# Last rows normalised on another engine, a slab turned inside a half product, and the selection moved within an expert

## The edit

ScalarE normalises the rows of the last two tiles, with a shift (minus mean times scale) that VectorE computes. The low parts of the last tile's rows are made on VectorE after the masks, and no longer on GpSimd. The token numbers of the listing operand are written earlier, into another buffer. TensorE's order of the router product of tile 6 and of the turn of the last rows is exchanged, and the number and size of dummy matmuls are changed. Slots of the first expert are reduced straight to integers. The weight cuts of the first expert are spread between its evictions. Slab 3 is turned after one piece of the first half gate product. In every expert with a successor the comparisons for the next expert stand between the two steps of the first piece's activation.

```diff
--- before.py
+++ after.py
@@ -194,7 +194,6 @@
         last_raw = view(keys_region, 6144, 512, F16, "p (l d) -> p l d", l=2)
 
         g_diff, g_ahead = (view(query_region, 512 * n, 512, F32, "p (t a b) -> p t a b", t=QT, a=E) for n in range(2))
-        tok_w = view(work, 11264, QT * E * 5 // 2, BF16, "p (t e c) -> p t e c", t=QT, e=E)
         slot = view(work, 11424, QT * E, F32, "p (t e) -> p t e", t=QT)
         masks = view(query_region, 1024, (QT + 1) * E // 2, F16)
         mask = masks[:, 0:QT * E].rearrange("p (t e) -> p t e", t=QT)
@@ -215,13 +214,14 @@
 
         scratch = sb("scratch", [P, P])
         bias_hl = sb("bias_hl", [P, 2, D], F16)
+        tok_w = bias_hl[:, :, :].rearrange("p n d -> p (n d)")[:, 0:QT * E * 5].bitcast(BF16).rearrange("p (t e c) -> p t e c", t=QT, e=E)
         bias_one = sb("bias_one", [P, P], F16)
         q_now = [view(work, 9728, 512, F16, "p (h q) -> p h q", h=HQ), bias_hl[:, :, :].rearrange("p n (h q) -> p (n h) q", h=HQ // 2)]
         bv_col = sb("bv_col", [P, DK])
         wr_raw = sb("wr_raw", [P, DK, E])
         wr_hl = sb("wr_hl", [P, 2, DK, E], F16)
         wr_centred = sb("wr_centred", [P, 2, DK, E], F16)
-        logit_scale = sb("logit_scale", [P, 1])
+        logit_scale, row_shift = (sb(n, [P, 1]) for n in ("logit_scale", "row_shift"))
         temp = sb("temp", [P, 1])
         r_temp = sb("r_temp", [P, 1])
         row_scales = sb("row_scales", [P, 5 * H])
@@ -305,7 +305,7 @@
         q_cleared = sem("q_cleared")
         q_now_ready, pool_passed = (sem(n) for n in ("q_now_ready", "pool_passed"))
         logits_full = sem("logits_full")
-        wr_centring, raw_hi, raw_cut, ranked = (sem(n) for n in ("wr_centring", "raw_hi", "raw_cut", "ranked"))
+        wr_centring, raw_hi, raw_cut, ranked, row_scaled = (sem(n) for n in ("wr_centring", "raw_hi", "raw_cut", "ranked", "row_scaled"))
 
         gate_exp, dist_ready = sem("gate_exp"), sem("dist_ready")
         mask_ready, count_full, n_ready = sem("mask_ready"), sem("count_full"), sem("n_ready")
@@ -823,7 +823,6 @@
             raw_low(0)
             raw_low(1)
             early_members(own)
-            rows_low(QT - 1)
 
 
             def gather(i, par):
@@ -1022,6 +1021,10 @@
             def normalise_rows(j):
                 act.wait_ge(norm_ready, 2 * j + 2)
                 nc.scalar.activation(x1_norm, x1, ACT.Identity, bias=x1_mean[:, 0:1], scale=x1_scale[:, 0:1]).then_inc(x1_normed, 1)
+
+            def normalise_last(j):
+                act.wait_ge(row_scaled, j - QT + 3)
+                nc.scalar.activation(x1_norm, x1, ACT.Identity, bias=row_shift[:, 0:1], scale=ln_rstd[:, 0:1]).then_inc(x1_normed, 1)
 
             def cut_rows(j):
                 act.wait_ge(x1_normed, j + 1)
@@ -1097,6 +1100,7 @@
                 if half:
                     ins.then_inc(w_hi[0], 1)
 
+            normalise_last(QT - 2)
             cut_rows(QT - 2)
             exp_logits(0, GATED[0], bank(LOGIT_BANKS[0]), r_temp[:, 0:1])
             for g in range(DK):
@@ -1120,8 +1124,9 @@
                 nc.scalar.activation(tok_T[:, DK * l:DK * l + DK, (QT - 1) * P:QT * P], bank(X1_BANKS[l]).rearrange("p (k t) -> p k t", k=DK),
                                      ACT.Copy).then_inc(x1T_out, 1)
             exp_logits(1, slice(QT - 2, QT - 1), bank(LOGIT_BANKS[1]), r_temp[:, 0:1])
-            act.wait_ge(norm_ready, 2 * (QT - 2) + 1)
+            act.wait_ge(row_scaled, 2)
             exp_logits(2, slice(QT - 1, QT), bank(LOGIT_BANKS[2]), logit_scale[:, 0:1])
+            normalise_last(QT - 1)
             cut_rows(QT - 1)
             cut_weights(0, 0, 1)
             act.wait_ge(dist_ready, 2)
@@ -1489,8 +1494,15 @@
                 nc.vector.tensor_tensor(mask[:, GATED[n], :], zone, best, ALU.add).then_inc(mask_ready, 1)
 
             var, y, t = ln_a[:, 0:1], ln_rstd[:, 0:1], ln_b[:, 0:1]
+
+            def row_scale_and_shift():
+                nc.vector.scalar_tensor_tensor(row_shift[:, :], ln1_mv[:, 0:1], -1.0, y, ALU.mult, ALU.mult).then_inc(row_scaled, 1)
+
             dve.wait_ge(const_ready, 9)
             dve.wait_ge(q_now_ready, 4 * QT)
+            nc.vector.memset(masks[:, QT * E:QT * E + E], 0.0)
+            own.mark(nc.vector.tensor_copy(tok_w[:, :, :, 0], tokens(token[:, 1, :])))
+            own.mark(nc.vector.tensor_copy(tok_w[:, :, :, 1], tokens(token[:, 2, :])))
             own.link(nc.vector.tensor_copy(slot_now[:, :], token[:, 2, :]))
             nc.vector.tensor_scalar(ident, column[:, :], slot_now[:, 0:1], None, ALU.is_equal).then_inc(ident_ready, 1)
             dve.wait_ge(x1_added, QT - 1)
@@ -1499,7 +1511,7 @@
             own.link(nc.vector.bn_aggr(ln1_mv[:, :], ln1_stats[:, 0, :]))
             own.link(nc.vector.tensor_scalar(var, ln1_mv[:, 1:2], LN_EPS, None, ALU.add))
             rsqrt(own, var, y, t)
-            nc.vector.tensor_scalar(x1_norm, x1, ln1_mv[:, 0:1], y, ALU.subtract, ALU.mult).then_inc(x1_normed, 1)
+            row_scale_and_shift()
             for g in range(DK):
                 dve.wait_ge(probs_turned[0], g + 1)
                 nc.vector.tensor_scalar(last_T[0][:, 512 * g:512 * g + 512], bank(PROB_BANKS[0][g]), SUBNORMAL, None, ALU.mult).then_inc(probsT_out[0], 1)
@@ -1519,18 +1531,16 @@
             own.link(nc.vector.bn_aggr(ln1_mv[:, :], ln1_stats[:, :, :].rearrange("p n s -> p (n s)")))
             own.link(nc.vector.tensor_scalar(var, ln1_mv[:, 1:2], LN_EPS, None, ALU.add))
             rsqrt(own, var, y, t)
-            nc.vector.tensor_tensor(logit_scale[:, :], y, r_temp[:, :], ALU.mult).then_inc(norm_ready, 1)
+            own.mark(nc.vector.tensor_tensor(logit_scale[:, :], y, r_temp[:, :], ALU.mult))
+            own.after(own.n)
+            row_scale_and_shift()
             nc.vector.tensor_reduce(g_rank[:, GATED[0], :], g_ahead[:, GATED[0]], AX.X, ALU.add).then_inc(ranked, 1)
-            dve.wait_ge(x1_cut, QT - 1)
-            nc.vector.tensor_scalar(x1_norm, x1, ln1_mv[:, 0:1], y, ALU.subtract, ALU.mult).then_inc(x1_normed, 1)
-            nc.vector.memset(masks[:, QT * E:QT * E + E], 0.0)
             closeness(1)
             compare(1)
             count_nearer(1)
             rank(1)
             members(1)
-            own.mark(nc.vector.tensor_copy(tok_w[:, :, :, 0], tokens(token[:, 1, :])))
-            own.mark(nc.vector.tensor_copy(tok_w[:, :, :, 1], tokens(token[:, 2, :])))
+            rows_low(QT - 1)
             dve.wait_ge(count_full, 1)
             place, count = bank(1)[:, 0:QT * E].rearrange("p (t e) -> p t e", t=QT), bank(1)[:, QT * E:QT * E + E]
             own.link(nc.vector.tensor_tensor(g_tmp[:, :, :], place, tokens(token[:, 0, :]), ALU.subtract))
@@ -1540,8 +1550,10 @@
                 nc.vector.tensor_scalar(select[:, t, :], slot_row[:, :], slot[:, t, 0:1], None, ALU.is_equal).then_inc(select_ready, 1)
             nc.vector.tensor_reduce(n_max[:, :], count, AX.X, ALU.max).then_inc(n_ready, 1)
             dve.wait_ge(list_full, 1)
-            own.link(nc.vector.tensor_reduce(slot_tok_f[:, :], psum[:, 4:4 + DK, 0:2], AX.X, ALU.add))
-            nc.vector.tensor_copy(slot_tok[0][:, :], slot_tok_f[:, :]).then_inc(slots_ready, 1)
+            with nc.allow_low_precision("whole numbers below 1024"):
+                nc.vector.tensor_reduce(slot_tok[0][:, :], psum[:, 4:4 + DK, 0:2], AX.X, ALU.add).then_inc(slots_ready, 1)
+            dve.wait_ge(w_hi[0], 1)
+            cut_columns(0, slice(0, P)).then_inc(first_cut, 1)
             dve.wait_ge(gate_exp, 5)
             own.mark(nc.vector.tensor_tensor(g_fb[:, :, :], g_fb[:, :, :], g_best[:, :, :], ALU.mult))
             own.link(nc.vector.tensor_tensor(g_w[:, :, :], g_w[:, :, :], g_zone[:, :, :], ALU.mult))
@@ -1554,16 +1566,17 @@
             own.link(nc.vector.tensor_tensor(g_tmp[:, :, :], g_w[:, :, :], tok_w[:, :, :, 2], ALU.subtract))
             own.link(nc.vector.tensor_copy(tok_w[:, :, :, 3], g_tmp[:, :, :]))
             nc.vector.tensor_tensor(tok_w[:, :, :, 4], g_tmp[:, :, :], tok_w[:, :, :, 3], ALU.subtract).then_inc(first_weights_listed, 1)
-            for m in range(2):
-                dve.wait_ge(w_hi[m], 1)
-                for n in range(2):
-                    cut_columns(m, slice(n * P, n * P + P)).then_inc(first_cut, 1)
             dve.wait_ge(first_weights_listed, 2)
             nc.vector.tensor_reduce(slot_w[0][:, :], bank(3)[:, 0:3 * DK].rearrange("p (s c) -> p s c", c=3), AX.X, ALU.add).then_inc(first_weights_listed, 1)
             for t in range(DK):
                 dve.wait_ge(rows_turned[1], t + 1)
                 nc.vector.tensor_copy(x_sel_T[0][:, t, DK:2 * DK, :].rearrange("p k t -> p (k t)"), bank(5 + 2 * (t % 2))
                                       ).then_inc(rows_out[1], 1)
+                if t == 0:
+                    dve.wait_ge(w_hi[1], 1)
+                if t < DK - 1:
+                    m, n = ((0, 1), (1, 0), (1, 1))[t]
```

(21 more changed lines are left out.)

## The program it belongs to

```python
x = x + attention(layernorm(x), ctx)              # x: 2 x 512 x 512
y = layernorm(x)
inh = sigmoid(y @ Wr / temperature)               # 1024 tokens x 8 experts
in_zone = (inh >= LOWER) & (inh <= UPPER)
distance = abs(inh - CENTER)
weights = exp(-distance / 0.1) * in_zone
fb_w = exp(-distance / 0.3) * top2_mask           # normalised; used where no expert is in the zone
weights = where(no_expert, fb_w, weights)         # then divided by their sum
h = silu(y @ Wg[e]) * (y @ Wu[e])
out = x + sum_e weights[:, e] * (h @ Wd[e])
```

## Where the time went without the edit

| what | value |
|---|---|
| median of 3 runs | 734.25 us (729.81 to 736.99) |
| profiled execution | 732.51 us, span 730.7 us |
| granted TensorE clock, mean | 0.984 |
| busy: TensorE, VectorE, ScalarE, GpSimd | 85%, 78%, 63%, 55% |
| granted clock, 442 to 458 us and 458 to 469 us | 0.84 and 0.84 |
| granted clock, 469 to 478 us and 478 to 488 us | 1.00 and 1.00 |

### Profiler output for the unedited kernel

The page is one execution under the profiler, slowest core; times in us unless marked ns, Lnnn a source line. Parts: engine busy times, 40 slices in busy tenths (PEclk is TensorE's granted clock), DMA queues, the critical chain, the costliest instruction groups (busy, mean ns, idle before and its releaser), DMA issues.

```text
span 730.7 us, 15785 instructions
## 1 busy us (share of the span) xinstructions
PE 624.0 (85%) x5302; PEld 326.3 (45%) x5302; DVE 568.9 (78%) x926; ACT 461.5 (63%) x557; POOL 404.9 (55%) x456
## 2 busy tenths in 40 slices
PE   6999999766767777687777778689999999999995
PEld 3444444233434434343434346355555555555543
DVE  4997778999999999999999999874736447374430
ACT  6344359689878989898989897333444334353421
POOL 5254456545677878787877875415433454334503
PEclk9999999899999999999999998999999999999999
DMA  7777766999989999999999999258696977978624
GB/s 251 197 149 169 173 144 123 166 181 191 184 162 190 192 186 195 190 185 193 185 199 186 198 176 181 74 187 216 173 252 142 245 191 206 251 134 240 135 35 58
DMA packets 318516, 129.42 MB, mean 177 GB/s; under 512 B 293508, under 2 KB 293508, under 8 KB 318472
## 3 DMA queue, kind: packets, MB, share of 16 engines
q1 hardware_dynamic: 311296, 112.64, 72.1%
q0 software_dynamic: 7168, 16.26, 11.0%
q10 hardware_dynamic: 8, 0.01, 0.0%
HBM read 44.33 MB, written 12.06 MB: 77 GB/s over the span
## 4 chain that ended last, share of the span: by engine, by line
PE 51%; issue 13%; DVE 12%; DMA 8%; SPq 8%; ACT 3%; POOL 2%; ACTq 0%; DVEq 0%; POOLq 0%
PE psum L1655 46%; DMA work<-work 8%; DVE spare L1395 6%; DVE spare L1386 3%; SPq L483 3%; SPq L481 3%; ACT work L1062 3%; PE psum L1826 2%; SPq L450 1%; PE psum L1660 1%; PE psum L1975 1%; POOL work L672 1%; POOL out_dram L847 1%; PE psum L1785 1%; DMA work<-x_rows,slot_tok 1%
## 5 line engine op out<-in xcount | busy, mean ns | idle before, releaser
L1062 ACT ACTIVATE work<-spare,exp_bias 128x2048 uint8<-128x2048 f32 (+1 forms) x127 | 253.1, 1994 | 33.2 <-POOL exp_bias L678 21.5
L1395 DVE TENSOR_SCALAR_CACHE_REDUCE spare<-psum,q_step_now 128x1024 f32<-128x1024 f32 x128 | 162.5, 1275 | 2.9 <-PE psum L1826 2.8
L672 POOL CAST work<-work 128x2048 int16<-128x2048 uint8 x70 | 132.4, 1892 | 41.0 <-DMA work<-work 38.5
L1386 DVE TENSOR_SCALAR_CACHE_REDUCE spare<-psum,q_step_now 128x2048 f32<-128x2048 f32 x64 | 150.3, 2349 | 1.0 <-PE psum L1826 0.9
L1826 PE MATMUL psum<-keys_region,work 128*128 128x512 f16 x256 | 75.3, 397 | 44.1 <-DVE spare L1395 25.9
L835 POOL DMA_INDIRECT work<-x_rows,slot_tok x32 | 50.8, 1587 | 86.0 <-DVE slot_w L1587 71.9
L1826 PE MATMUL psum<-keys_region,bias_hl 128*128 128x512 f16 x256 | 71.0, 383 | 29.7 <-DVE spare L1395 22.9
L847 POOL DMA_INDIRECT out_dram<-keys_region,slot_tok x32 | 51.7, 1616 | 76.0 <-ACT keys_region L1155 69.2
L1655 PE MATMUL psum<-work,spare 128*128 128x480 f16 (+1 forms) x396 | 79.2, 360 | 0.9 <-DVE work L1565 0.9
L1785 PEld LDWEIGHTS psum<-values_region,work 128*128 128x128 f16 x2016 | 65.7, 96 | 31.8 <-POOL work L672 18.0
L1655 PE MATMUL psum<-work,keys_region 128*128 128x480 f16 x384 | 78.9, 366 | 0.0
(11 more groups left out here) (250 smaller groups left out, 1026.8 us busy)
## 6 DMA issues: line engine op xcount, KB each, us to landing
spare<-in_L_ffn_Wd_dram SPq DMA_DIRECT2D x8, 1024.0 KB, 15.5
spare<-in_L_ffn_Wg_dram SPq DMA_DIRECT2D x7, 1024.0 KB
spare<-in_L_ffn_Wu_dram SPq DMA_DIRECT2D x7, 1024.0 KB, 11.6
work<-in_ctx_dram SPq DMA_DIRECT2D x3, 1024.0 KB, 5.8
work<-work SPq DMA_TRANSPOSE x174, 3.7
token_region<-in_L_xattn_Wkv_dram SPq DMA_DIRECT2D x2, 1024.0 KB, 6.3
resid<-in_x_dram SPq DMA_DIRECT2D x2, 1024.0 KB, 8.6
out_dram<-work SPq DMA_DIRECT2D x8, 256.0 KB, 2.6
```

The lines of the kernel that those rows point to most:

```text
L672: nc.gpsimd.tensor_copy(p_T_int[h % 4], pair_bytes[h % 4]).then_inc(unpacked, 1)
L1062: nc.scalar.activation(p_out, scores, ACT.Exp, bias=exp_bias[:, h % 4:h % 4 + 1], scale=-1.0, accum_out=p_sum[:, h:h + 1]).then_inc(exp_do ...
L1386: nc.vector.tensor_scalar(staged[h % 4], psum[:, at:at + 4, :].rearrange("p b k -> p (b k)"), q_step_now[:, h:h + 1], None, ALU.mult, ALU.min,
L1395: nc.vector.tensor_scalar(staged[h % 4][:, 1024 * c:1024 * c + 1024], psum[:, at:at + 2, :].rearrange("p b k -> p (b k)"), q_step_now[:, h ...
```

## Expected

VectorE's chain of small steps was taken to bound most of the stretch between attention and the first expert, then the gather, then TensorE. Terms of 0.8 + 0.3 + 0.9 - 0.1 + 0.4 + 0.2 + 0.6 + 0.65 gave 3.75 us: 730.5 us, range 726 to 735.

## On the chip

Change in run time: -0.4%.

| | before | after |
|---|---|---|
| median | 731.49 us, 22 runs (728.14 to 736.99) | 727.74 us, 22 runs (725.37 to 731.56) |
| ratio | | 0.996, 95% interval 0.9946 to 0.9974 |
| profiled execution | 732.51 us | 731.33 us |
| granted clock, mean | 0.984 | 0.977 |

Both kernels were timed in 22 runs each; the median of before given at the start was of three. The kernel became faster by 0.4%, 1.9 to 4.0 us by the interval. The profiled execution after lies at the slow end of its 22 runs, 3.6 us above their median, so the spans of the two traces differ by only 1.1 us. What sets this execution apart is a main finding.

The account below looks back on a forecast made before the run.

Parts of the forecast that it names:

- The mask and list chain: From the last projection to the first expert's token list: fewer, shorter VectorE steps and a faster list save 1.7 us.
- the 0.4 of the forecast: In the first expert's token list: with half-size dummies between its matmuls, the list ends 0.4 us earlier.
- The first expert: In the first expert: a shorter wait for the fourth slab and no wait for the next selection save 1.25 us.
- The two waits on TensorE: In the first expert: the 0.87 us wait for the fourth slab shrinks by 0.6, the 0.68 us selection wait goes (0.65).
- The front: Behind attention: VectorE evicts 1.6 us earlier, but ScalarE normalises ahead of its own evictions; 0.8 us counted as gain.
- The dummies: Before the count: six more should shrink TensorE's 3 us pause and the 0.58 clock after it; no gain counted.
- The way to a slower kernel: Fourteen dummies at half clock hold the count back 2.5 us, and the last rows' late store holds the gather: 736 us.

## Looking back

### Why the prediction was right in its total and wrong in its first step

The forecast was a gain of 3.75 us out of the stretch between attention and the second expert, and from the 734.25 us of the first three runs it made 730.5 us. Measured were 731.49 us before and 727.74 us after, a ratio of 0.996 (0.9946 to 0.9974), which is 1.9 to 4.0 us. The total came out, with one term without the gain that it was given. That the medians differ by exactly 3.75 us is luck: the ratio gives 2.9 us. The 730.5 us was 2.8 us high because the first three runs before were.

**Main cause.** The gain is made in two places. First, VectorE's chain of small steps from the last projection to the first expert's token list: 13.32 us before, 11.36 after, and 11.36 to 11.43 in every trace that leaves it alone. Second, the first expert, from the turn of its third slab to the second expert's products: 13.49 us before, 12.15 after. With that part alone undone the ratio to before went from 0.996 to 0.9984, about 1.75 us, with intervals that overlap; undone in a kernel without the wait at the front it went from 0.9942 to 0.9977, 2.6 us, with intervals that do not.

**The mask and list chain, forecast 1.7 us, measured 1.96.** This step was right. The timelines show it as 0.27 us for a normalisation less on VectorE and a shift more, 1.00 for a comparison that no longer meets GpSimd (1.28 us before, 0.28 after), 0.37 for a faster list and 0.20 for one reduction instead of two. With the subtraction put back on GpSimd the chain took 0.5 us more, because a 128x16 step went from 0.17 to 0.69 us. With the larger dummies put back it took 0.4 us more, the 0.4 of the forecast. The other pieces were not undone alone. The timings can't resolve these two; the traces can.

**The first expert, forecast 1.25 us, 1.34 by the traces from the third slab's turn on, about 1.75 and 2.6 by the ratios.** The two waits on TensorE were sized well: 0.87 us became 0.40, and 0.68 went. What was missing is that the row of four weight cuts on VectorE stood beside the gather instructions of GpSimd. The timeline of the kernel before, VectorE's cuts and two of the gathers:

```profile
469.54 2.50 DVE L1454 SCALAR_TENSOR_TENSOR spare<-spare 128x512 f16<-128x512 f32 x4
...
469.59 1.49 POOL L835 DMA_INDIRECT work<-x_rows,slot_tok  x1 [0.30 <-issue]
471.38 1.49 POOL L835 DMA_INDIRECT work<-x_rows,slot_tok  x1 [0.30 <-issue]
```

In the kernel after the same gathers take 0.96 and 0.95 us, which brings the last gather instruction 1.06 us forward. With the cuts put back in one row they took 1.49 and 1.48 us again, in another such run only one did. Little of this reached the end, as the turn of the third slab shows, TensorE before and then after:

```profile
475.42 0.61 PE L1890 MATMUL psum<-query_region,work 128*128 128x128 f16 x8 [1.42 <-DMA work<-x_rows,slot_tok]
```

```profile
475.76 0.61 PE L1903 MATMUL psum<-query_region,work 128*128 128x128 f16 x8 [0.94 <-ACT work L1171]
```

Before, the turn waited for the gathered rows and came 7.38 us after the first gather began; with the old order in the kernel after, 7.49 and 7.08. In the five traces with the new order it waited for an eviction instead and came 6.74 to 8.08 us after it. So the shorter gathers are not shown to be the reason why the times moved by more than the forecast. In the pair with the one-tensor shift, where one gather instruction was lengthened, they can have given 0.34 us at most (7.08 against 6.74). What the rest of the 1.75 and 2.6 us is stays open.

**The front, forecast 0.8 us faster, in the profile 1.5 us slower.** This is the step that failed. It said that without the 2.14 us normalisation on VectorE the evictions there start 1.6 us earlier. But the long normalisation was long because a cast on GpSimd had begun 0.04 us ahead of it; in the kernel before:

```profile
444.50 1.89 POOL L672 CAST work<-work 128x2048 int16<-128x2048 uint8 x1 [1.62 <-DMA work<-work]
```

The new shift, a 128x1 operation with two tensors in SBUF, has the same trouble: 1.55 us. ScalarE, which now waits for the shift and normalises before it evicts, started the last head's evictions 3.68 us after the last exponential (3.11 before). The projection behind them on TensorE ran at a granted clock of 0.50 and took 2.72 us (1.73 before, 1.47 at full clock). These two, 0.57 and 0.99 us, are the loss of the front stage, which runs from the last exponential to the first addition of the last projection and took 9.36 us before and 10.87 after. Written with the scale as a per-partition scalar, the shift took 0.21 us beside the same cast, this stage fell from 10.87 to 8.43 us, and the kernel took 726.14 us. The page SBUF — State Buffer of the Trainium skill says under "Who interferes with whom" that a VectorE instruction with two SBUF inputs contends with a GpSimd instruction that reads SBUF, and one with at most one such input, outside the two-port modes, does not. The trace of the shift agrees: 1.55 against 0.21 us. The form alone is not a safe rule: the normalisation itself has one SBUF tensor and two per-partition scalars, over 512 columns, and took 2.14 us beside the cast against 0.54 without it. Whether it ran in such a mode no run here shows.

**It does not happen in every execution.** Shift and cast start within 0.4 us of each other in most of the traces. In two runs with the same code at this place the shift began before the cast (by 0.18 and 0.99 us) and took 0.16 us. VectorE and GpSimd in the first of them, where only the dummies were put back:

```profile
443.51 0.16 DVE L1499 SCALAR_TENSOR_TENSOR row_shift<-ln_mv,ln_rstd 128x1 f32<-128x1 f32 x1
...
443.69 1.89 POOL L672 CAST work<-work 128x2048 int16<-128x2048 uint8 x1 [1.57 <-DMA work<-work]
```

The front stage then took 7.8 us, against 10.87 us in the two where the cast was first. With the normalisation itself back on VectorE it came 0.17 us ahead of the cast and took 0.55 us, the stage took 8.01 us, and that kernel's median, 727.93 us, is no different. So moving the normalisation to ScalarE gains 0.2 us in the traces where VectorE is first, loses 1.5 us where the cast is, and was worth nothing measurable in the times. That the slow order makes the upper part of the kernel's 725.37 to 731.56 us is likely, since the kernel with the one-tensor shift stayed within 725.69 to 727.17 in six runs; but only profiled executions show the order, and in a kernel with that shift and the old expert part three of twelve runs took over 730 us all the same. How the kernel before divides between the orders is open too.

**The dummies.** The forecast said that the pause of 3 us and the half clock behind it should shrink. The pause did (2.99 to 0.29 us). The granted clock from 464 to 466 us was 1.00 instead of 0.58 in the profiled pair, but 0.50 to 0.55 in four of the five other traces with fourteen dummies, and what decides it is open. The half clock counts even where it falls on dummies, as needed matmuls queue behind them: twelve dummies behind the token list took 2.75 us at full clock and 4.44 to 5.28 us in the four other traces with the new expert part, where the clock was 0.50 for most of them, and the stage from the first gather to the second expert was 18.89 to 19.81 us long just as they released the first slab's turn earlier or later. In the profiled execution after they ran at full clock, but TensorE then idled 1.22 us ahead of the weight list, as a weight cut of 0.68 us now stands in front of the weights on VectorE (0.54 us with the cuts behind them). It ran at 0.50 from 472 to 474 us while slabs were turned, and that stage took 20.23 us.

**The way to a slower kernel.** This path was put at 736 us: dummies at half clock hold the count back by 2.5 us, and a late store of the last rows holds the gather. The price is not added up: 2.5 us on top of 730.5 gives 733, and the store had no size. Dummies that hold the count back were not seen: the count waited 0.29 us for the masks. The late store was real but small. The wait list of GpSimd after:

```profile
POOL work L834 <- DMA out_dram<-work: 6.3, 1, 6.3
```

The gather's last releaser is now the store of the output, which landed 0.4 us after the slots, and the gather starts 1.32 instead of 1.04 us after the slots: 0.28 us lost.

### What to carry to other kernels

When an operation is long because another engine works beside it, taking it away can move the wait to the next operation, however small: look for what runs beside it and until when. A form with one SBUF tensor freed a 128x1 step here, while the normalisation of 512 columns, also with one, was held, so try the form in its place. Dummy matmuls are not free where needed matmuls queue behind them. Look also at what VectorE's two-tensor operations do to GpSimd's gathers, not only the reverse, and then whether the gather is what the next step waits for. Where two engines come to a shared point within fractions of a microsecond, one profile shows one of two outcomes, so compare stages over several profiles.

### What the runs showed of the hardware that was not expected

- A 128x1 operation with two SBUF tensors took 1.55 us beside a GpSimd cast and 0.16 us ahead of it; with one tensor and a per-partition scalar, 0.21 us beside it. A 128x512 normalisation with one tensor and two per-partition scalars took 2.14 us beside it and 0.55 ahead of it.
- Indirect gather instructions on GpSimd took 0.95 us alone and 1.49 us beside 512-column weight cuts with two SBUF tensors on VectorE, in five of six cases.
- The order of shift and cast decides about 3 us in the stage behind it (10.87 against 7.8 us), more than the wait of the shift itself: the evictions begin 2.0 us later (3.68 against 1.7 us), and twelve matmuls at a granted clock of 0.50 take 2.72 instead of 1.47 us.
- The same twelve dummy matmuls of 512 columns took 2.75 us at a granted clock of 1.00 and 5.28 us at 0.50.
